# Masks of the second attention with queries across partitions: one bf16 product for a unit's whole mask

### What does this kernel compute?

```
att  = einsum('bhqd,bhkd->bhqk', q, k) / sqrt(16)
att  = where(causal, att, -inf)
y    = einsum('bhqk,bhkd->bhqd', softmax(att), v)
attc = einsum('bhqd,bhkd->bhqk', qc, kc) / sqrt(16)
y    = y + einsum('bhqk,bhkd->bhqd', softmax(attc), vc)
y    = y.transpose(0, 2, 1, 3).reshape(B, T, C) @ Wp + bp
```

### What was edited?

The own masks keep their layout and become bf16, with the bf16 identity as weights in place of the float32 one. The side units get masks of their own in the layout of the side banks: `tile_mask` (queries across partitions, keys along the free dimension; two equal copies for the first tile and one for the second) and `halo_mask` turned the same way. A side unit's mask is now one product with the bf16 identity as weights and up to 512 mask columns moving, in place of two or four products with the mask's 128x128 block as weights and the float32 identity moving. A load of `tile_mask` (384 KB) and its conversion on GpSimd are new. The staging buffers, the shapes and the dictionary of inputs, which follow suit, are left out here.

```diff
--- before.py
+++ after.py
@@ -304,8 +304,9 @@
         mask_q = sb("mask_q", [P, P], BF16)
         mask_k = sb("mask_k", [P, P], BF16)
         identr = sb("identr", [P, P], F32R)
-        own_mask = sb("own_mask", [P, TT, MASKED], F32R)
-        halo_mask = sb("halo_mask", [P, TT, P], F32R)
+        own_mask = sb("own_mask", [P, TT, MASKED], BF16)
+        tile_mask = sb("tile_mask", [P, 3, 2 * P], BF16)
+        halo_mask = sb("halo_mask", [P, TT * P], BF16)
         own = sb("own", [P, TT, NQ], F32)
         join = sb("join", [P, 2, P], F32)
         halo_valid = sb("halo_valid", [P, 1], F32)
@@ -576,10 +578,6 @@
 
             return 16 * PAIR_LOADS * (p // RING2 + 1)
 
-        def mask_of(j):
-
-            return own_mask[:, 2 * j + 1 if j < 2 else 2 * (j - 2), :]
-
         def tiles_of(t):
 
             return t[:, 0:2 * TILE_STEP].rearrange("p (s n) -> p s n", s=2)[:, :, 0:P]
@@ -607,7 +605,8 @@
                 eng.dma_start(t[:], a[name].rearrange("(k p) n -> p k n", p=P)).then_inc(w_in, 16)
             setup = [(convw[:], a["L0_ffn_conv_w"].rearrange("(c p) o k -> p c (o k)", p=P)),
                      (convb[:], a["L0_ffn_conv_b"].rearrange("(c p) -> p c", p=P)),
-                     (own_mask_in[:], a["own_mask"]), (halo_mask_in[:], a["halo_mask"]), (join[:], a["join"]),
+                     (own_mask_in[:], a["own_mask"]), (tile_mask_in[:], a["tile_mask"]),
+                     (halo_mask_in[:], a["halo_mask"]), (join[:], a["join"]),
                      (halo_valid[:], a["halo_valid"]), (own[:], a["own"].rearrange("(t p) n -> p t n", p=P))]
             for n, name in enumerate(("L0_attn_bo", "L0_xattn_bp")):
                 setup.append((rows[:, n, :], a[name].partition_broadcast(P)))
@@ -1044,12 +1043,9 @@
                     if (near, p) in CLEARED:
                         eng.wait_ge(rows_cleared, CLEARED[near, p])
 
-                def masked(dst, mask, j0):
-
-                    for x in range(dst.shape[1] // P):
-                        mm = eng.matmul(dst[:, x * P:(x + 1) * P], mask(j0 + x), identr[:, :], start=False, stop=True,
-                                        skip_group_check=True)
-                    return mm
+                def masked(dst, mask):
+
+                    return eng.matmul(dst, identb[:, :], mask, start=False, stop=True, skip_group_check=True)
 
                 if kind == "cross":
                     p, ab, tile, half = what[1:]
@@ -1063,7 +1059,7 @@
                     head_in(p)
                     eng.matmul(bank, qpad_of(near, p, ab)[:, c0:c1], keys_of(near, p)[:, keys(0, S)],
                                start=True, stop=True)
-                    mm = masked(bank[:, 2 * P:4 * P], lambda j: mask_of(j)[:, c0 - LATE:c1 - LATE], 2)
+                    mm = masked(bank[:, 2 * P:4 * P], tile_mask[:, 2, :])
                 elif kind == "near_a":
                     ab = what[1]
                     c0, c1 = TILE_COLS[0]
@@ -1071,8 +1067,7 @@
                         head_in(p)
                         eng.matmul(bank[:, 2 * P * x:2 * P * (x + 1)], qpad_of(near, p, ab)[:, c0:c1],
                                    keys_of(near, p)[:, keys(0, 2 * P)], start=(x == 0), stop=True, skip_group_check=True)
-                    for x in range(BOTH):
-                        mm = masked(bank[:, 2 * P * x:2 * P * (x + 1)], lambda j: mask_of(j)[:, c0:c1], 0)
+                    mm = masked(bank, tile_mask[:, 0:2, :].rearrange("p x n -> p (x n)"))
                 else:
 
                     half = what[1]
@@ -1082,7 +1077,7 @@
                                         keys_of(near, p)[:, keys(half * TT, S)], start=(p == pairs[0]),
                                         stop=(p == pairs[-1]))
                     if near:
-                        mm = masked(bank, lambda j: halo_mask[:, j, :], 0)
+                        mm = masked(bank, halo_mask[:, :])
                 mm.then_inc(side_ready, 1)
 
             def sides(t, some=slice(None)):
@@ -1104,7 +1099,7 @@
                                         skip_group_check=True)
                 if s.near:
                     for ab in range(BOTH):
-                        mm = eng.matmul(bank[:, ab, 0:2 * MASKED].rearrange("p (x n) -> p x n", x=2), identr[:, :],
+                        mm = eng.matmul(bank[:, ab, 0:2 * MASKED].rearrange("p (x n) -> p x n", x=2), identb[:, :],
                                         own_mask[:, 2 * s.u:2 * s.u + 2, :], start=False, stop=True, skip_group_check=True)
                 mm.then_inc(own_scored, 1)
 
@@ -1831,7 +1826,8 @@
             eng.drain().then_inc(slots_ready, 1)
             eng.wait_ge(i_loads, 16 * SETUP_LOADS)
             for first, last in ((0, 2), (2, 0)):
-                op = eng.tensor_copy(own_mask[:, first // 2::2, :], own_mask_in[:, last:last + 2, :])
+                eng.tensor_copy(own_mask[:, first // 2::2, :], own_mask_in[:, last:last + 2, :])
+            op = eng.tensor_copy(tile_mask[:], tile_mask_in[:])
             op.then_inc(i_masks, 1)
             eng.tensor_copy(halo_mask[:], halo_mask_in[:]).then_inc(i_masks, 1)
 
@@ -1936,13 +1932,19 @@
         return NEG if 0 <= token < key else 0.0
 
     own_mask = np.zeros((P, TT, MASKED), np.float32)
-    halo_mask = np.zeros((P, TT, P), np.float32)
+    tile_mask = np.zeros((P, 3, 2 * P), np.float32)
+    halo_mask = np.zeros((P, TT * P), np.float32)
     for j in range(TT):
         for p in range(P):
             for c in range(MASKED):
                 own_mask[p, j, c] = masks(j * P + p, tokens[c if j < 2 else LATE + c])
             for x, token in enumerate(halo):
-                halo_mask[p, j, x::32] = masks(j * P + p, token)
+                halo_mask[x::32, j * P + p] = masks(j * P + p, token)
+            for q in range(P):
+                if j < 2:
+                    tile_mask[q, 0:2, j * P + p] = masks(j * P + p, tokens[q])
+                else:
+                    tile_mask[q, 2, (j - 2) * P + p] = masks(j * P + p, tokens[TILE_STEP + q])
```

More of the change, by code:

```diff
@@ L430, in decoder_layer @@
         own_mask_in = sb("own_mask_in", [P, TT, MASKED], F32, sroom)
-        halo_mask_in = sb("halo_mask_in", [P, TT, P], F32, sroom)
+        tile_mask_in = sb("tile_mask_in", [P, 3, 2 * P], F32, sroom)
+        halo_mask_in = sb("halo_mask_in", [P, TT * P], F32, sroom)
         del other_slots
@@ L1897, in _ @@
                 eng.tensor_tensor(conv[:, c % 2, :], conv[:, c % 2, :], tq[:, c % 2, :], ALU.add).then_inc(first_tap, 1)
-SETUP_LOADS = 15
+SETUP_LOADS = 16
 SHAPES = {
@@ L1908 @@
     'L0_ffn_w1': (HID, D), 'L0_ffn_conv_w': (HID, 1, 3), 'L0_ffn_conv_b': (HID,), 'L0_ffn_w2': (D, HID),
-    'own': (S, NQ), 'own_mask': (P, TT, MASKED), 'halo_mask': (P, TT, P), 'join': (P, 2, P),
+    'own': (S, NQ), 'own_mask': (P, TT, MASKED), 'tile_mask': (P, 3, 2 * P), 'halo_mask': (P, TT * P), 'join': (P, 2, P),
     'halo_valid': (P, 1),
@@ L1957, in constants @@
     valid = np.array([[float(0 <= halo[p // 32] < S)] for p in range(P)], np.float32)
-    return {"in_own": own, "in_own_mask": own_mask, "in_halo_mask": halo_mask, "in_join": join, "in_halo_valid": valid}
+    return {"in_own": own, "in_own_mask": own_mask, "in_tile_mask": tile_mask, "in_halo_mask": halo_mask, "in_join": join, "in_halo_valid": valid}
 def kernel(**inputs):
```

### What did one profiled run look like?

How to read it: one execution, slowest core, us unless ns; L and a number is a source line. 1 busy time by engine, 2 the same in 40 slices (tenths; PEclk the granted TensorE clock), 3 DMA queues, 4 the chain that set the end, 5 groups by cost and what they waited for, 6 DMA issues and landing times.

```text
span 360.7 us, 7953 instructions; the slowest of 8 cores (355.7 to 360.7 us)
## 1 busy us (share of the span) xinstructions
PE 313.2 (87%) x2523; PEld 217.2 (60%) x2523; DVE 215.0 (60%) x453; ACT 153.0 (42%) x291; POOL 81.1 (22%) x110
## 2 busy tenths in 40 slices
PE   5869898899998989999887899999999999897262
PEld 4334344776687878877545666866866766544121
DVE  0166967665657754256285787466567272484845
ACT  2234343333243334513321234566567777535630
POOL 2134800312232233890000000110110000006800
PEclk9989999999999999999998999999999999999769
DMA  6868393654567754706232111220430000000000
GB/s 146 260 182 195 63 237 75 134 120 104 128 140 171 155 119 122 231 2 123 62 70 56 42 25 32 57 67 2 89 82 11 2 1 3 0 2 0 0 1 31
DMA packets 21719, 30.14 MB, mean 84 GB/s; under 512 B 6576, under 2 KB 14512, under 8 KB 21680
## 3 DMA queue, kind: packets, MB, share of 16 engines
q1 hardware_dynamic: 21680, 29.63, 35.1%
HBM read 10.39 MB, written 0.26 MB: 30 GB/s over the span
## 4 chain that ended last, share of the span: by engine, by line
PE 68%; DVE 8%; issue 6%; DMA 6%; ACT 4%; DVEq 3%; POOLq 3%; POOL 1%; SPq 1%; ACTq 0%
PE ps_o L1127 8%; PE ps L1102 7%; PE ps_o L811 5%; DMA qk<-qk 4%; PE ps L951 4%; PE ps_s L1058 3%; PE ps_o L870 3%; POOLq L1895 2%; PE ps_s L782 2%; PE ps_o L843 2%; PE ps L749 2%; PE ps L979 2%; PE ps_s L870 2%; PE ps L870 2%; PE ps_s L784 2%
## 5 line engine op out<-in xcount | busy, mean ns | idle before, releaser
L1366 ACT ACTIVATE probs<-ps 128x520 f32<-128x520 f32 (+1 forms) x80 | 50.8, 648 | 47.4 <-PE ps L1102 35.9
L1272 ACT ACTIVATE p_wide<-ps_s 128x512 f32<-128x512 f32 (+1 forms) x48 | 25.3, 527 | 49.5 <-PE ps_s L787 48.7
L1844 POOL TENSOR_TENSOR pl_wide<-p_wide 128x512 f16<-128x512 f32 (+1 forms) x32 | 25.9, 826 | 77.0 <-ACT p_wide L1272 77.0
L1432 DVE TENSOR_REDUCE mx<-ps 128x1 f32<-128x512 f32 (+1 forms) x64 | 28.1, 483 | 13.0 <-PE ps L752 12.9
L1638 DVE TENSOR_REDUCE mx_half<-ps_s 128x1 f32<-128x512 f32 x43 | 28.4, 686 | 8.1 <-PE ps_s L1058 7.8
L811 PE MATMUL ps_o<-v,p_wide 128*128 128x64 bf16 (+1 forms) x480 | 29.7, 193 | 0.3 <-POOL pl_wide L1844 0.3
L1102 PE MATMUL ps<-qpad_c,keys_c 128*128 128x260 f32 x128 | 28.9, 312 | 1.0 <-ACT qpad_c L1338 0.9
L811 PEld LDWEIGHTS ps_o<-v,p_wide 128*128 128x128 bf16 x480 | 26.8, 98 | 3.8 <-issue 2.7
L811 PE MATMUL ps_o<-v,pl_wide 128*128 128x65 bf16 x320 | 28.1, 193 | 0.0
L1102 PEld LDWEIGHTS ps<-qpad_c,keys_c 128*128 128x128 f32 x128 | 21.2, 189 | 9.5 <-issue 7.5
L1127 PE MATMUL ps_o<-probs,vc 128*32 128x260 f32 x256 | 24.1, 393 | 1.0 <-ACT sums L1318 1.0
(11 more groups left out here) (277 smaller groups left out, 665.2 us busy)
## 6 DMA issues: line engine op xcount, KB each, us to landing
qk<-qk SPq DMA_DIRECT2D x48, 256.0 KB, 3.6
keys_c<-st_ck SPq DMA_DIRECT2D x8, 256.0 KB, 3.7
wv<-in_L_attn_Wv SPq DMA_DIRECT2D x2, 512.0 KB, 8.0
w1n<-in_L_ffn_w SPq DMA_DIRECT2D x1, 1024.0 KB, 10.4
w2n<-in_L_ffn_w SPq DMA_DIRECT2D x1, 1024.0 KB, 6.2
wq<-in_L_attn_Wq SPq DMA_DIRECT2D x1, 1024.0 KB, 5.2
wk<-in_L_attn_Wk SPq DMA_DIRECT2D x1, 1024.0 KB, 6.6
wo<-in_L_attn_Wo SPq DMA_DIRECT2D x1, 1024.0 KB, 7.7
```

The costliest lines, as they stand in the source:

```text
L1272: eng.activation(p_wide[:, t % WIDE_RING, 0:w], ps_s[:, t % 2, 0:w], ACT.Exp, scale=SCALE1)\
L1366: eng.activation(probs[:, s.t % PRING, :, 0:w], score_bank(s)[:, :, 0:w], ACT.Exp, scale=SCALE2)\
L1432: op = eng.tensor_reduce(mx[:, s, qt:qt + 1], ps[:, bank, c:c + P * (qt + 1)], AX.X, ALU.max)
L1844: eng.tensor_tensor(pl_wide[:, s, 0:w], p_wide[:, s, 0:w], upper(p_wide[:, s, 0:w]), ALU.subtract)\
```

### How long did it take before?

| what | before |
|---|---|
| time, median of 3 runs | 374.33 us (374.33, 374.55, 364.42) |
| the profiled execution: time / span of its slowest core | 362.27 us / 360.7 us |
| spans of the eight cores | 355.7 to 360.7 us |
| busy: PE / PEld / DVE / ACT / POOL | 313.2 / 217.2 / 215.0 / 153.0 / 81.1 us |
| matmuls | 2523 |
| chain that ended last: PE / DVE / issue / DMA / ACT | 68 / 8 / 6 / 6 / 4 % |
| 225 to 240 us: PE / DVE / ACT busy | 14.94 / 8.01 / 8.00 of 15.00 us, PE clock 1.00 |
| 255 to 270 us: PE / DVE / ACT busy | 14.76 / 8.81 / 9.36 of 15.00 us, PE clock 1.00 |
| loads of own_mask and halo_mask | 264 KB and 256 KB, once per core |

### Did it help?

The edit saved 1.2% of the run time.

The kernel after takes 359.45 us in the median (357.93 to 370.67, 4 runs), against 369.38 us for the kernel before (363.79 to 374.55, 4 runs). The ratio is 0.988, with a 95% interval of 0.9845 to 0.9916: 1.2% faster, some 4.4 us of 364 (3.1 to 5.6).

The account below looks back on a forecast made before the run. TensorE was taken as nearly always at work around the second attention's scores: savings of 2.2, 1.4 and 1.1 us make 4.7, of which 3.7 reach the end. Forecast 370.6 us, 1% faster, within 359 to 373.5.

Parts of the forecast that it names:

- The main cause: Second attention's scores on TensorE: products priced by distance between starts; 80 mask products become 28, 4.7 us saved including own masks.
- the own masks: Sixteen own steps of the second attention: 1.1 us of TensorE's time saved; of 4.7 us on the chain, a fifth lost.
- The side masks: Side units of the second attention: of their 5.5 us on the chain of waits, somewhat over half lost.
- units of four products: Twelve side units, 8 of the first query tile and 4 of the halo: 0.18 us saved each, 2.2 us together.
- those of two: Sixteen side units with two mask products: 0.20 us becomes about 0.11 us each, saving 1.4 us together.
- a pair of own masks: Own steps on TensorE: a pair goes from 0.30 us to about 0.23 us, 1.1 us over sixteen steps.
- Gain swallowed by other waits: Second attention: of TensorE's 4.7 us, 3.7 reach the end; elsewhere VectorE's maxima or ScalarE's exponentials end the wait.
- What is added: Early in the kernel: a 384 KB load and a 768-column conversion, about 0.9 us on GpSimd, no effect at the end.
- The way named as strongest to the other side: The load delays the first qk transfers by 2 us and TensorE merely waits for maxima: costs 1 us or so, 375.5 us.

### Why was the prediction right, and what it left out?

The forecast was 1% faster by 3.7 us; measured were 1.2% (interval 0.8 to 1.6%), and 3.23 us in the stage that the change touches, the second attention's scores and sums. It was right in direction and size; how its steps fared:

- *The main cause.* The float32 mask products were bound by their weight loads. Each brought a float32 block of 128x128 into TensorE (188 ns recorded, 0.11 us from load to load) to stream only 128 columns behind it, so the four that a side unit (scores with queries across partitions) needs for its causal mask took 0.40 us as read between recorded starts. Where the same 128 columns moved over float32 weights of 98 columns, the distance was 0.086 us, so it is the weights that set it. In bf16 the load is recorded at 96 ns and hides: the products of 128 columns start 0.056 us apart, so four take 0.22 us, no more than one of 512 (twenty of these took 4.48 us, 0.22 each). With the type changed alone, all 80 products and the old layout kept, the kernel took 360.89 us against 363.45 for before (0.9918, 0.9893 to 0.9943), and the stretch from the first to the last weighing product fell from 105.11 to 102.58 us. That is 2.53 of the 3.23 us, 78% of the gain.
- *What the forecast left out.* It compared one bf16 product of 512 columns with four float32 ones, 0.22 against 0.40 us. The comparison holds, but it moved two things at once and never priced four bf16 products, so it could not say that the new layout and the fused product were not needed for most of the gain. The first attention's bf16 masks of 128 columns, 0.05 us apart in the trace of before, already showed that price.
- *What the layout and the single product bring.* The other 0.70 us. A float32 product mostly follows a unit's mask, and its weight load of 0.11 us must hide behind the mask's last streaming product. 512 or 384 columns hide it; 128 columns (0.056 us) do not, and leave 0.055 us open. Cutting the mask into 384 and then 128 columns lengthened the stretch from 101.88 to 102.14 us; 128 and then 384 left it at 101.89. In both the number of products was the same. That accounts for the twelve units of 512 columns. For the sixteen others (one product of 256 columns in place of two of 128) the rest, some 0.45 us, was not run by itself. But from the first mask product of such a unit to the second score product behind it the traces have 0.30 us with the type alone and 0.24 after, in five units per core, the same 0.06 us as in the units of 512 columns (0.41 and 0.35). The Trainium skill, page "TensorE: Matmul & The Clock Gate", section "Step-by-step: what each phase is for", says that weight loads are pulled ahead of running products so that the next tile's weights come in while this one streams. The two orders agree with it, 3.91 against 4.02 us between two groups.
- *The terms by size.* The forecast put the own masks (those of the scores with keys across partitions) at a fifth of their 4.7 us on the chain of waits, about 0.9 us; changed alone they brought 0.80. The side masks were put at the rest, about 2.8; alone they brought 2.61. The sum of 3.7 us is 0.5 above the 3.23 of the stage. The prices per unit on TensorE were off both ways: units of four products saved 0.22 us and not 0.18 (from the first mask product to the second score product behind it 0.57 us before, 0.35 after; four loads 0.11 us apart are 0.44 us, where the forecast took 0.40 from recorded starts), those of two 0.10 and not 0.09, a pair of own masks some 0.05 (0.80 us over sixteen) and not 0.07.
- *Gain swallowed by other waits.* The forecast had 4.7 us of TensorE's time and let 1.0 go, to waits for VectorE's maxima or ScalarE's exponentials. The size came out: TensorE's waits between 203 and 309 us grew from 2.7 to 3.7 us (mean of the cores). The kind did so in part: waits for maxima grew from 0.4 to 0.8 us, none was for exponentials, and the largest growth, 2.3 to 2.9 us, was in waits for ScalarE to copy the weighed sums out of PSUM, which the forecast did not name. Why that copy ends the wait more often now is not shown.

TensorE's waits on core 1 (us in total, times, longest), before:

```profile
PE ps_o L1127 <- ACT sums L1318: 2.0, 5, 0.7
PE ps_s L1081 <- DVE mx_half L1638: 0.3, 1, 0.3
```

and after:

```profile
PE ps_o L1122 <- ACT sums L1313: 2.3, 5, 0.8
PE ps_s L1035 <- ACT sums L1313: 0.7, 1, 0.7
PE ps_s L1076 <- DVE mx_half L1643: 0.3, 1, 0.3
PE ps_s L1076 <- DVE mx_half L1633: 0.3, 1, 0.3
```

- *What is added costs nothing that shows.* The conversion was put at 0.9 us on GpSimd, took 0.82, and some 16 us pass between the last mask and GpSimd's next work. With the load and the conversion alone, which nothing used, the ratio was 0.9984 (0.9963 to 1.0006). The way named as strongest to the other side, the first transfers of qk being late, did not show in the time.
- *The time in microseconds.* 370.6 us was forecast, from a median of 374.33 for the kernel before; the median of 359.45 lies 11 us lower and only just inside the range of 359 to 373.5. The change brought 4.4 us where 3.7 were forecast, so most of the 11 us isn't its doing, and that the median lies inside the range is partly luck; the ratio and the stage are the test of the forecast.
- *What stays open.* The whole program gained 4.4 us by the ratio, the stage 3.23 us; the interval of the first begins at 3.1, so no further source is shown, and none was found in the parts ahead or behind.

### What carries over to other kernels?

Price a small matmul by the longer of its weight load and its streaming, from start to start: here a float32 load of 128x128 (0.11 us) hid behind 260 moving columns (0.12 us) and not behind 128, while a bf16 one hid behind 128. Values that are exact in bf16, such as 0 and 1, or whose exact size doesn't matter, such as a mask's large negative number, belong in bf16 before any layout is changed; that alone was worth four fifths of the stage's gain here. When a product is cut in pieces, put the longest last if the next weight load is a float32 one.

### What did the hardware show that was not expected?

Four bf16 products of 128 columns with four weight loads stream in the time of one of 512 columns with one load: they start 0.056 us apart, 0.22 us for the four, against 0.22 us, though each load is recorded at 96 ns. And two products of 384 and 128 columns against 128 and 384 differ by 0.055 us per unit, 4.02 against 3.91 us over two units, only by their order. That is the 0.11 us of a float32 load less the 0.056 us of 128 streaming columns.

The start of the stage is less steady than the rest: from the first own score product to the first weighing product some cores take 11.5 to 11.8 us and others 12.6 to 13.5 (single ones up to 14.6), in every kernel run here, while the 102 to 105 us that follow agree within 0.3 us between the cores. What sets it was not looked for; a difference of 1 us in that part alone should not be read as an effect of a change.
